# A gated cross-attention and expert layer: another order at the beginning, and in the routing more idle products, a shorter top-k and a pause of GpSimd

**Trace summary.** The page is one execution under the profiler, slowest core; times in us unless marked ns, Lnnn a source line. Parts: engine busy times, 40 slices in busy tenths (PEclk is TensorE's granted clock), DMA queues, the critical chain, the costliest instruction groups (busy, mean ns, idle before and its releaser), DMA issues.

```text
span 409.2 us, 10917 instructions
## 1 busy us (share of the span) xinstructions
PE 376.3 (92%) x3755; PEld 358.7 (88%) x3755; DVE 305.2 (75%) x690; ACT 259.0 (63%) x477; POOL 182.0 (44%) x164
## 2 busy tenths in 40 slices
PE   2889986899999998879999999999999999999996
PEld 2789975888888987458899999999999999999996
DVE  7699987899889888686946739194774919379586
ACT  4388976988888888988525436252544525152595
POOL 3256676877877877667450210405040140500054
PEclk9999997999999999779999999999999999999999
DMA  7547999666757580102048530504233050300023
GB/s 231 171 139 227 266 262 267 162 168 185 195 159 199 148 286 27 41 6 72 32 147 169 206 105 8 198 0 121 84 103 103 13 192 0 103 1 2 2 91 115
DMA packets 44083, 51.19 MB, mean 125 GB/s; under 512 B 3638, under 2 KB 37908, under 8 KB 44052
## 3 DMA queue, kind: packets, MB, share of 16 engines
q1 hardware_dynamic: 42420, 49.22, 40.7%
q10 hardware_dynamic: 1632, 1.57, 1.3%
HBM read 36.95 MB, written 8.45 MB: 111 GB/s over the span
## 4 chain that ended last, share of the span: by engine, by line
PE 72%; DVE 13%; ACT 5%; issue 4%; DMA 2%; POOL 1%; SPq 0%; DVEq 0%; ACTq 0%
PE ps L1417 18%; PE ps L1419 18%; PE ps L1421 18%; DVE mneg L1078 5%; PE ps L1487 3%; PE ps L1689 2%; PE ps L1773 2%; PE ps L1679 2%; PE ps L1525 1%; PE ps L1526 1%; PE ps L1588 1%; DMA cin<-in_ctx_dram 1%; PE ps L1436 1%; ACT p L810 1%; DVE o L1156 1%
## 5 line engine op out<-in xcount | busy, mean ns | idle before, releaser
L661 POOL TENSOR_TENSOR w_lo<-w1raw,w_hi 128x2048 fp32r<-128x2048 f32 x7 | 36.4, 5202 | 119.4 <-ACT w_hi L891 119.4
L636 POOL TENSOR_TENSOR p_lo<-p,p_hi 128x512 f16<-128x512 f32 x64 | 74.5, 1172 | 21.8 <-ACT p_hi L818 21.5
L948 ACT ACTIVATE h<-ps,const_t 128x528 f32<-128x528 f32 x64 | 44.8, 700 | 39.6 <-PE ps L1421 35.4
L1417 PE MATMUL ps<-xs_hi,w_hi 128*128 128x264 f32 x256 | 52.6, 284 | 1.3 <-ACT h L948 1.0
L1417 PE MATMUL ps<-h_hi,w_hi 128*128 128x264 f32 x256 | 53.0, 288 | 0.0
L1419 PE MATMUL ps<-xs_lo,w_hi 128*128 128x264 f32 x256 | 52.5, 284 | 0.0
L1421 PE MATMUL ps<-xs_hi,w_lo 128*128 128x264 f32 x256 | 52.5, 283 | 0.0
L896 ACT ACTIVATE w_hi<-w2raw 128x2048 fp32r<-128x2048 f32 x8 | 15.4, 1920 | 58.4 <-PE ps L1421 58.4
L1421 PE MATMUL ps<-h_hi,w_lo 128*128 128x264 f32 x256 | 52.1, 285 | 0.0
L1419 PE MATMUL ps<-h_lo,w_hi 128*128 128x264 f32 x256 | 52.1, 285 | 0.0
L1385 DVE TENSOR_SCALAR xsel<-ps,const_t 128x528 f32 (+1 forms) x16 | 12.3, 768 | 48.2 <-PE ps L1421 48.1
(11 more groups left out here) (202 smaller groups left out, 1035.3 us busy)
## 6 DMA issues: line engine op xcount, KB each, us to landing
w1raw<-in_L_ffn_w_dram SPq DMA_DIRECT2D x8, 1024.0 KB, 4.8
w2raw<-in_L_ffn_w_dram SPq DMA_DIRECT2D x8, 1024.0 KB, 5.4
vring<-vparts SPq DMA_DIRECT2D x8, 400.0 KB, 3.6
qk_scratch<-qparts SPq DMA_DIRECT2D x16, 192.0 KB, 2.5
qk_scratch<-kparts SPq DMA_DIRECT2D x16, 192.0 KB, 2.5
qst<-qk_scratch SPq DMA_DIRECT2D x16, 192.0 KB, 3.0
kst<-qk_scratch SPq DMA_DIRECT2D x16, 192.0 KB, 3.4
hot_t<-rank_rows SPq DMA_DIRECT2D x8, 264.0 KB
```

The costliest lines, as they stand in the source:

```text
L636: pool.tensor_tensor(p_lo[r][:, heads, :], p32[:, g], p_hi[r][:, heads, :], ALU.subtract).then_inc(plo_ready, 1)
L661: pool.tensor_tensor(w1_lo[:], w1raw[:], f32(w1_hi[:]), ALU.subtract).then_inc(w1lo_ready, W1_PIECES)
L948: act.activation(h32[m % 2][:], ps[:, 2 * (m % 2):2 * (m % 2) + 2, 0:HALF], ACT.Gelu, bias=b1_col(e, m)).then_inc(gelu_done, 1)
L1417: pe.matmul(outs[j], hi, rhs_hi[j], start=first, stop=False)
```

**Starting point.**

| | before |
|---|---|
| median of 3 runs | 410.69 us (410.22 to 410.87) |
| profiled execution: time, span | 411.09 us, 409.2 us |
| busy: PE, DVE, ACT, POOL | 376.3, 305.2, 259.0, 182.0 us |
| chain that ended last: PE, DVE, ACT, issue, DMA | 72%, 13%, 5%, 4%, 2% |

**Task.**

```python
# x, ctx: 16 batches x 128 tokens x 256; 16 heads; 8 experts, hidden size 1024
x = x + tanh(g_xattn) * attention(layernorm(x), ctx, ctx, Wq, bq, Wk, bk, Wv, bv, Wo, bo)

def ffn(x):                                   # x is layernorm(x) here
    scores = softmax(einsum('bsd,ed->bse', x, router_w), axis=-1)
    gate_vals, sel_idx = top_k(swapaxes(scores, 1, 2), 33)   # each expert takes 33 tokens of each batch
    tokens = x[b_idx, sel_idx]
    h = gelu(einsum('becd,edh->bech', tokens, w1) + b1)
    y = einsum('bech,ehd->becd', h, w2) + b2
    return zeros_like(x).at[b_idx, sel_idx].add(y * gate_vals[..., None])

x = x + tanh(g_ffn) * ffn(layernorm(x))
```

**Patch.** At the beginning, TensorE does 20 idle products before the first turns and 4 after them, turns x ahead of the context, and turns the bias rows after the first Q projection. ScalarE and VectorE split x ahead of the context. The rest of x is loaded in two pieces, with the next context between them, and the context after that is also loaded by SyncE. In the routing, the first round of top-k reads PSUM and the copy is left out, the idle products become 17 and 4 where they were 10 and 2, and GpSimd waits for the ranks before the token split of batch 9. The high part of the first expert's w2 is made in two halves, after the second and the fourth block of h.

```diff
...
     dve_step, pool_step = sem("dve_step"), sem("pool_step")
     passed = sem("passed")
-    x_landed = [sem(f"x_landed{r}") for r in range(3)]
+    x_landed = [sem(f"x_landed{r}") for r in range(4)]
     c_landed = [sem(f"c_landed{r}") for r in range(2)]
...
         load_x(1, 2, 4)
         load_ctx(sp, 0, 1)
-        load_x(2, 4, NB)
+        load_x(2, 4, 8)
+        load_ctx(sp, 1, 0)
+        load_x(3, 8, NB)
         load_w(3, Wo)
...
             sp.dma_start(vring[n][:].rearrange("p c h w -> p (c h w)"),
                          vparts[:, bass.ds(4 * i + 2 * n, 2)].rearrange("p c h w -> p (c h w)")).then_inc(ring_landed[n], 16)
+        load_ctx(sp, 1, 1)
         store(0, 0)
...
         def low_tokens(first, last):
             for b in range(first, last):
+                if b == 9:
+                    pool.wait_ge(rank_ready, 1)
                 pool.wait_ge(thi_ready, b + 1)
...
         high_w(0)
         ln_root(0, 0)
+        high_in(0, 0, 0)
         high_w(1)
         high_in(0, 0, 1)
-        high_in(0, 0, 0)
+        high_w(2)
         ln_root(0, 1)
-        high_w(2)
         act.wait_ge(bias_ready, 1)
...
             last = is_known(i) and i == NP // 2 - 1
             for r in range(2):
-                if not last:
+                if not last and not (is_known(i) and i == 0):
                     load_ctx(act, i + 1, r)
...
             act.wait_ge(w2_landed, 16 * (e + 1))
             need(act, y_done, KD * e)
-            act.activation(w2_hi[:], w2raw[:], ACT.Copy).then_inc(w2hi_ready, 1)
+            act.activation(w2_hi[:], w2raw[:], ACT.Copy).then_inc(w2hi_ready, 2)
+
+        def first_w2(half):
+            rows = slice(MH // 2 * half, MH // 2 * (half + 1))
+            act.wait_ge(w2_landed, 16)
+            act.activation(w2_hi[:, rows], w2raw[:, rows], ACT.Copy).then_inc(w2hi_ready, 1)
         act.wait_ge(lshift_ready, 1)
...
                 act.activation(h32[m % 2][:], ps[:, 2 * (m % 2):2 * (m % 2) + 2, 0:HALF], ACT.Gelu,
                                bias=b1_col(e, m)).then_inc(gelu_done, 1)
-                if is_known(e) and e == 0 and m == 1:
-                    high_w2(0)
+                if is_known(e) and e == 0 and m in (1, 3):
+                    first_w2(m // 2)
             last = is_known(e) and e == NE - 1
...
         def stats_in(i, r):
             p = 2 * i + r
-            dve.wait_ge(x_landed[min(p, 2) if is_known(p) else 2], 16)
+            dve.wait_ge(x_landed[(0, 1, 2, 2)[p] if is_known(p) and p < 4 else 3], 16)
             rows = rows_in(i, r)
...
         dve.wait_ge(w_hi_ready, 1)
         dve.tensor_tensor(by_dim_out(w_lo[0][:]), by_dim(wraw[:, 0]), by_dim_out(f32(w_hi[0][:])), ALU.subtract).then_inc(wq_lo_ready, 1)
+        low_in(0, 0, 0)
         dve.wait_ge(bias_landed, 16 * 3)
...
                         bias_rows[:, 0, :].rearrange("r (h d) -> r d h", d=DK)).then_inc(bias_sorted, 1)
         low_in(0, 0, 1)
-        low_in(0, 0, 0)
         whole_norm(0, 1)
...
         dve.wait_ge(score_tr, 1)
-        step.then_wait(dve.tensor_copy(work[:, 0, :], ps[:, 0, 0:P]))
         full, some = CAP // 8, CAP % 8
         turns = full + (some > 0)
+        left = ps[:, 0, 0:P]
         for n in range(turns):
-            step.then_wait(dve.max(top8[:], work[:, n % 2, :]))
+            step.then_wait(dve.max(top8[:], left))
             if n == full:
                 step.then_wait(dve.memset(top8[:, some:], TAKEN))
-            step.then_wait(dve.match_replace(work[:, (n + 1) % 2, :], top8[:], work[:, n % 2, :], TAKEN))
+            step.then_wait(dve.match_replace(work[:, (n + 1) % 2, :], top8[:], left, TAKEN))
+            left = work[:, (n + 1) % 2, :]
         step.then_wait(dve.tensor_scalar(chosen[:], work[:, turns % 2, :], 0.0, None, ALU.is_lt))
...
         def low_w2(e, n):
             rows = slice(MH // W2_PIECES * n, MH // W2_PIECES * (n + 1))
-            dve.wait_ge(w2hi_ready, e + 1)
+            dve.wait_ge(w2hi_ready, 2 * e + 1 + n // (W2_PIECES // 2))
             dve.tensor_tensor(w2_lo[:, rows], w2raw[:, rows], f32(w2_hi[:, rows]), ALU.subtract).then_inc(w2lo_ready, 1)
...
             return ins
-        def turn_in(i, r):
+        def turn_in(i, r, which=slice(0, 2)):
             p = 2 * i + r
-            for bank, src, low, done in ((1, cin, clo_ready, tc_done), (0, xn, xlo_ready, tx_done)):
+            for bank, src, low, done in ((1, cin, clo_ready, tc_done), (0, xn, xlo_ready, tx_done))[which]:
                 if bank:
...
         def project(i, r):
             p = 2 * i + r
-            pe.wait_ge(xlo_ready, p + 1)
-            pe.wait_ge(clo_ready, p + 1)
             first = is_known(i) and p == 0
             for n, hi, lo, bank, free, done in ((0, xt_hi, xt_lo, 2, qrest_ready, q_done), (1, ct_hi, ct_lo, 3, krest_ready, k_done)):
+                pe.wait_ge((xlo_ready, clo_ready)[n], p + 1)
                 need(pe, free, p)
...
                                       w_lo[n][:, k, m * P:m * P + P], [hi[r][:, k, :]], [lo[r][:, k, :]], k == 0, k == KD - 1)
                 ins.then_inc(done, 1)
+                if first and n == 0:
+                    turn_bias()
             need(pe, vrest_ready, p)
...
                 pe.matmul(ps[:, bank, 0:columns], ident_b[:], head_row[:, 0:columns // P, :], start=True, stop=True)
         pe.wait_ge(ident_ready, 1)
-        turn_in(0, 0)
-
-        pe.wait_ge(bias_sorted, 1)
-        pe.transpose(ps[:, 7, 0:3 * KD], bias_rows[:, 1, :], ident[0:3 * KD, 0:3 * KD])
-        pe.transpose(ps[:, 7, 3 * KD:6 * KD], bias_rows[:, 0, :], ident[0:3 * KD, 0:3 * KD]).then_inc(bias_tr, 1)
+        pe.wait_ge(head_ready, 1)
+        idle_products(20, 5, P)
+        turn_in(0, 0, slice(1, 2))
+        turn_in(0, 0, slice(0, 1))
+        idle_products(4, 5, P)
+
+        def turn_bias():
+            pe.wait_ge(bias_sorted, 1)
+            pe.transpose(ps[:, 7, 0:3 * KD], bias_rows[:, 1, :], ident[0:3 * KD, 0:3 * KD])
+            pe.transpose(ps[:, 7, 3 * KD:6 * KD], bias_rows[:, 0, :], ident[0:3 * KD, 0:3 * KD]).then_inc(bias_tr, 1)
+
         def stacked(st, u, g, h):
...
         pe.wait_ge(score_ready, 1)
         pe.transpose(ps[:, 0, 0:P], score[:].rearrange("p b e -> p (b e)"), ident[:]).then_inc(score_tr, 1)
-        idle_products(10, 3, 4 * P)
+        idle_products(17, 3, 4 * P)
         pe.wait_ge(rank_ready, 1)
         pe.transpose(ps[:, 1, 0:P], rank[:], ident[:]).then_inc(rank_tr, 1)
-        idle_products(2, 3, 4 * P)
+        idle_products(4, 3, 4 * P)
```

**Outcome.** Run time went down by 0.65%.

| | before | after |
|---|---|---|
| median of 13 runs each | 410.69 us (408.80 to 411.83) | 408.44 us (405.03 to 410.52) |
| ratio to before | | 0.9935 (95%: 0.9912 to 0.9959) |
| profiled execution: time, span | 411.09, 409.2 us | 409.09, 407.3 us |
| busy: PE, DVE, ACT, POOL | 376.3, 305.2, 259.0, 182.0 us | 379.3, 302.6, 259.4, 182.2 us |

The account below looks back on a forecast made before the run. The prediction took the kernel to be bound by TensorE with short waits in between. It summed 4.2 (beginning), 1.0 (routing) and 0.2 us (w2) to 5.4 us, so 405.3 us, with a range of 403.3 to 408.0 us.

Parts of the forecast that it names:

- The earlier doubling of the pace: First projections: 20 idle products before the turns let about 20 of 36 products gain 0.1 us each, 2 us.
- x turned and split first: Beginning: the split of the context's low part no longer stands ahead of the first product, about 0.8 us.
- those 0.69: Beginning: the 0.69 us for ct_lo, the context's low part, said to stand ahead of the first product.
- The earlier context: Stage A: asking much earlier for the context of the next pair but one removes the 1.4 us wait at 26.87.
- Stage A is TensorE's after that: Stage A, once the context wait is gone: TensorE sets the pace, so the beginning's 4.2 us reach the end.
- The routing: Top-k to gathers: 17 idle products carry full speed, copy and part of scan go, first gathered batch earlier; 1.0 us kept.
- The way to the other side: Clock stays low in routing's pause, 17 products delay rank's turn over 2 us, stage B loses early gain: 412.5 us; slower 0.03.
- w2 in halves: First expert: halving w2 frees ScalarE earlier, but VectorE is the busy one there, 0.2 us.

**Why the prediction was half right.**

The forecast was 5.4 us: 4.2 at the beginning, 1.0 in the routing, 0.2 for w2. Measured were 2.7 us (ratio 0.9935), and the time, 408.44 us, lies just above the range of 403.3 to 408.0. The side was right. **The main cause of the gain is the 20 and 4 idle products at the beginning**: without them the rest of the change took 409.83 us (ratio to before 0.9977, 0.9963 to 0.9992), and with them 408.44 (0.9935, 0.9912 to 0.9959). The rest is the routing, 1.0 us when it was changed alone (ratio 0.9975).

- **The earlier doubling of the pace: right in its mechanism, 2 us forecast, about 1.4 measured** (the whole change with and without these idle products, by the medians; 1.7 by the ratios, and 1.3 when they alone were added to the kernel before, 0.6 by the medians). The first 36 products came 0.21 us apart until 15.6 us, then 0.12. With the idle products the fast pace began at 9.6 to 13.2 us in four kernels' traces, without them at 13.6 to 15.6, and the lead at the start of stage B follows from how early those products end: 0.48 to 2.36 us against -0.03 to 0.93. The Trainium skill, page "TensorE: Matmul & The Clock Gate", section "What's actually happening", says that the half rate of 1.2 GHz is the default and that activity releases it. The traces agree, with 0.21 and 0.12 us a product. It also says that the moment varies by half a microsecond either way. Three kernels whose code is the same up to there had it at 9.6, 12.1 and 13.2 us, and the measurement decides.
- **The wide spread of the whole change** (405.0 to 410.5 us, where the kernel before has 408.8 to 411.8) goes with the later clock: its six executions with a mean granted clock of 0.983 or more took up to 407.9 us, its seven at 0.977 or less 408.4 or more, with a median of 409.09. How much of the 1.4 us is the early pace itself, and how much a clock that fell less later on, was not separated. The beginning of the change alone took 1.6 us less (ratio 0.9961) with mean clocks of 0.962 to 0.983, no higher than those of the kernel before, so the early pace pays without it.
- **x turned and split first: 0.8 us forecast; 0.3 us at the first product, and nothing that can be measured at the end.** In the old order the context was turned while TensorE waited for the normed x anyway, x's high part was ready at 8.80 us, and VectorE, done with the context's low part, was free for x at 9.04. So only 0.24 us of those 0.69 stood in x's way. In the whole change without the idle products the first product started at 9.39 us, against 9.69, but 0.04 us of that were left at the second pair. In the profiled execution of the whole change it started at 9.77, because Wq landed later and its high part, ahead of x on ScalarE, began at 4.96 us and not at 4.57.
- **The earlier context: 1.4 us forecast, none measured. This is the step that failed worst**, in the words "Stage A is TensorE's after that". The wait did vanish, and without the idle products TensorE turned the context 1.56 us earlier, but VectorE's instructions stood where they were before to 0.03 us, and TensorE waited for the x they normed. VectorE was full: from 17.9 to 28 us it waited nowhere longer than 0.15 us, before and after. So new order and earlier context together left stage A with a lead of -0.03 us; with the idle products alone, and the wait still there, it was 2.16. That VectorE holds these pairs up is read from these timelines. Giving it 0.5 us less to do for each pair (one subtraction cut to an eighth of its width) changed the time by nothing that could be told (ratios 0.9969 and 0.9977), and the 0.93 us of lead in that trace have two other causes in part, an earlier end of the first products and the one that follows.
- **The fall of the clock, not foreseen, was not the reason.** After the change the granted clock fell to 0.50 at 20 to 23 us, which looked like the price of the early rise. With TensorE's pause filled by idle products it stayed at 1.00, and TensorE was ready for the third pair's context 1.2 us earlier (24.66 against 25.90), but stage A gained nothing. For VectorE's norm of that pair's x took 1.68 us instead of 0.73, as GpSimd's subtraction of the rest of V now began while it ran (24.28) and not just after it (24.68). What the half clock costs on TensorE, the full clock costs on VectorE.
- **The routing: 1.0 us forecast, 1.0 measured.** Idle products were still running when the clock came back to 1.00, and the gathers, which had run at 0.50, began at full clock. In four traces with the new routing the lead grew by 1.18 to 1.19 us between the last token split before the gathers and the first expert. In two with the old routing it grew by 0.01 and shrank by 0.49; in the second of them TensorE idled for 3.57 us after its ten idle products, and the gathers ran at 0.50. The copy, the scan and the clock together make the gain; they were not taken apart. The pause of GpSimd halved the scan, 0.86 to 0.42 us, but the comparison before it went from 0.23 to 0.59. The Trainium skill, page "SBUF — State Buffer", section "SBUF: two separate sides", says that VectorE and GpSimd share a pair of ports as an exclusive lock. Both changes of duration agree with that: the wait moved to the instruction that now meets GpSimd.
- **The way to the other side was real, but rarer.** In one trace of a kernel with the new routing the clock stayed at 0.50, the 17 idle products took 6.60 us and held up the turn of rank by 1.2 us, and the routing's gain shrank from 1.19 to 0.05 us.
- **w2 in halves: 0.2 us forecast, none seen.** The lead was 2.19 us at the first block of the first expert and 2.19 at its last. It was not run alone.

**What to carry to other kernels.**

A wait on TensorE is worth what the next engine lets through: before counting a removed wait, look whether another engine's instructions would start any earlier, here VectorE's, which did not move. Before counting a faster clock on one engine, look what the others then meet earlier, here GpSimd's subtraction beside VectorE's norm. Idle products ahead of the first real work can pay although the engine had nothing to do, because they bring forward the moment of the faster pace. A train of idle products that spans a wait should be short enough to end in time even at half clock, or it becomes the wait.

**What the runs showed of the hardware that was not expected.**

- The granted clock reads 1.00 in the first 15 us, though the products come 0.22 us apart there and 0.12 us apart later at the same reading. The trace's first record of the clock stands where the pace doubles, at 15.63 us before and 12.90 after, and ahead of it the view has nothing but its 1.00. At the beginning the pace has to be read from the distance of the products.
- The granted clock of one and the same stage differs between executions: from 66 to 74 us it was 0.50 with the whole change and 1.00 with the pause filled, and the second trace led by almost 2 us more from there on (2.47 against 0.60 in the middle of stage B), more than the 1.6 us that the whole beginning is worth.
- VectorE's norm of x, two instructions, took 0.74 us free and 1.67 us when GpSimd's subtraction of 1.15 us ran beside it. Whether the two meet turns on 0.4 us, and it turned with the granted clock of TensorE.
